# Weight rounding paced through the second stage, x loaded first, and xn stores moved to SP

### What is the reference?

```python
xn = layernorm(x)                       # x: 16 x 2048 x 1024
# Mamba: a second LayerNorm, W_in, a causal convolution of 4 taps, silu,
xs, z = split(layernorm(xn) @ W_in.T); xc = silu(conv(xs))
dt_lo, B, C = split(xc @ W_xp.T); dt = softplus(dt_lo @ W_dt.T + b_dt)
h_t = exp(dt * A) * h_(t-1) + dt * xc * B          # 2048 x 16 states
mamba = xn + ((sum_n h * C + xc * D) * silu(z)) @ W_out.T
# ffn: attention between the 16 heads of a token, then 8 experts weighted by a gate
h = rmsnorm(xn); q = h @ Wq; k, v = split((h @ Wdown) @ Wup)
x1 = xn + softmax(q k / 8) v @ Wo; h2 = rmsnorm(x1)
ffn = x1 + sum_e gate_e * (h2 @ We[e])
out = xn + mamba + ffn
```

### What was edited?

The constants are issued after x, which comes in four row tiles with a semaphore each; POOL begins the rounding of W_in when those have landed, and W_in's units are waited for in pairs rather than fours. The stores of xn and x + xn go from POOL's queue to SP's, one row tile in each of the blocks 3 to 10 of the chunk. The first half of Wq is rounded in quarters in the chunks 2 to 5; its second half and the halves of Wo at the start of stage two. The 20 units of We and W_out are rounded one after every third product of POOL, from product 10 to product 67.

```diff
...
         s_aa = sem("s_aa")
-        s_wc = [sem(f"s_wc{i}") for i in range(4)]
+        s_wc = [sem(f"s_wc{i}") for i in range(8)]
         s_wcs = sem("s_wcs")
         s_wcf = sem("s_wcf")
-        s_wca = sem("s_wca")
+        s_wca = [sem(f"s_wca{i}") for i in range(4)]
         s_wcb = [sem(f"s_wcb{i}") for i in range(5)]
 
+        s_x0 = [sem(f"s_x0{j}") for j in range(4)]
         s_x = [sem(f"s_xld{i}") for i in range(2)]
...
         N_CONST = 19
+        by_half = lambda ap, half: ap.rearrange("p (k m) -> p k m", k=KD)[:, :, half * 512:(half + 1) * 512]
         rows = lambda ap, c: ap[c // 4, (c % 4) * TC:(c % 4 + 1) * TC, :].rearrange("(a p) d -> p a d", p=128)
...
             e.wait_ge(s_bcst, 16 * MC)
-            e.wait_ge(s_xnst, 16 * MC)
-            e.wait_ge(s_sxst, 16 * MC)
+            e.wait_ge(s_xnst, 64 * MC)
+            e.wait_ge(s_sxst, 64 * MC)
             e.wait_ge(s_btok, MC)
...
         def _(e):
+            for j in range(4):
+                e.dma_start(out=x_tm[0][:, j, :], in_=rows(x_h, 0)[:, j, :]).then_inc(s_x0[j], 16)
             c_const = Count(e, s_const)
...
                 if o < ID:
-                    e.wait_ge(s_wc[o // 4], 64)
+                    e.wait_ge(s_wc[o // 2], 32)
                 if o >= 3:
...
 
+            def store_xn(c, j):
+                e.wait_ge(s_xn, 4 * c + j + 1)
+                e.dma_start(out=rows(xn_scr, c)[:, j, :], in_=xn_tm[:, j, :]).then_inc(s_xnst, 16)
+
+            def store_sum(c, j):
+                e.wait_ge(s_sx, 4 * c + j + 1)
+                e.dma_start(out=rows(s1_scr, c)[:, j, :], in_=sx_tm[:, j, :]).then_inc(s_sxst, 16)
+
             def store_bc(c):
...
 
-            load_x(0)
             for o in range(NO):
...
                     load_x(c + 1)
+                if i in (3, 4, 5, 6):
+                    store_xn(c, i - 3)
+                if i in (7, 8, 9, 10):
+                    store_sum(c, i - 7)
                 if i == 6 and c >= 1:
...
             def load_wa(src, half):
-                e.dma_start(out=wa[:], in_=src.rearrange("p (k m) -> p k m", k=KD)[:, :, half * 512:(half + 1) * 512]).then_inc(s_wa, 16)
+                e.dma_start(out=wa[:], in_=by_half(src, half)).then_inc(s_wa, 16)
 
...
                     e.wait_ge(s_qmm, 4 * b + 2)
+                    if b == 0:
+                        e.wait_ge(s_wca[1], 16)
                     load_wa(wq_scr, 1)
...
                     e.wait_ge(s_qmm, 4 * b + 4)
+                    if b == 0:
+                        e.wait_ge(s_wca[2], 16)
                     load_wa(wo_scr, 0)
...
                     e.wait_ge(s_wmm, 4 * b + 2)
+                    if b == 0:
+                        e.wait_ge(s_wca[3], 16)
                     load_wa(wo_scr, 1)
...
             stage_one_done(e)
+            e.wait_ge(s_wcs, 32)
             e.dma_start(out=wdtT, in_=wdt_scr).then_inc(s_dl, 16)
...
                 load_xz(o)
-            e.wait_ge(s_wca, 32)
+            e.wait_ge(s_wca[0], 64)
             load_wa(wq_scr, 0)
...
             def small_rows(c):
+                if c == 0:
+                    e.wait_ge(s_wcs, 32)
                 e.wait_ge(s_xc, ID * (c + 1))
...
             transposed_rows(0)
-            e.wait_ge(s_wcs, 32)
             for o in range(NO):
...
             e.memset(consts_sb[:, 2:3], 1.0).then_inc(s_small, 1)
-            e.wait_ge(s_const, 16 * N_CONST)
-            e.tensor_scalar(bq_sb[:], bq_sb[:], 0.125, None, ALU.mult, ALU.bypass).then_inc(s_small, 1)
-            e.wait_ge(s_aexp, 1)
-            e.tensor_scalar(A_sb[:], A_sb[:], -1.0, None, ALU.mult, ALU.bypass).then_inc(s_small, 1)
-            e.wait_ge(s_small, 5)
 
             def statistics(c, j):
-                if j == 0:
-                    e.wait_ge(s_x[c % 2], 16 * (c // 2 + 1))
+                if c == 0:
+                    e.wait_ge(s_x0[j], 16)
+                elif j == 0:
+                    e.wait_ge(s_x[c % 2], 16 * ((c + 1) // 2))
                 for half in range(2):
...
                 if j == 0 and c >= 1:
-                    e.wait_ge(s_xnst, 16 * c)
+                    e.wait_ge(s_xnst, 64 * c)
                 e.tensor_scalar(xn_tm[:, j, :], x_tm[c % 2][:, j, :], mv[:, j, 0:1], rstd[:, j:j + 1], ALU.subtract, ALU.mult).then_inc(s_xn, 1)
...
                 normed_rows(0, j)
+            e.wait_ge(s_const, 16 * N_CONST)
+            e.tensor_scalar(bq_sb[:], bq_sb[:], 0.125, None, ALU.mult, ALU.bypass).then_inc(s_small, 1)
+            e.wait_ge(s_aexp, 1)
+            e.tensor_scalar(A_sb[:], A_sb[:], -1.0, None, ALU.mult, ALU.bypass).then_inc(s_small, 1)
             for o in range(NO):
...
             aa = Count(e, s_aa)
-            e.wait_ge(s_const, 16 * N_CONST)
-            e.activation(A_sb[:], A_sb[:], AF.Exp, bias=0.0, scale=1.0).then_inc(s_aexp, 1)
-            e.wait_ge(s_small, 5)
+            e.wait_ge(s_small, 3)
 
...
                 rows_for_w_in(0, j)
+            e.wait_ge(s_const, 16 * N_CONST)
+            e.activation(A_sb[:], A_sb[:], AF.Exp, bias=0.0, scale=1.0).then_inc(s_aexp, 1)
             transposed_out(0)
+            e.wait_ge(s_small, 5)
             for o in range(NO):
...
         def _(e):
+            for j in range(4):
+                e.wait_ge(s_x0[j], 16)
             for i in range(ID):
-                e.dma_start(out=win_scr[i], in_=win_h[i]).then_inc(s_wc[i // 4], 16)
+                e.dma_start(out=win_scr[i], in_=win_h[i]).then_inc(s_wc[i // 2], 16)
             e.dma_start(out=wxpT_sb[:].rearrange("p a b -> p (a b)"), in_=wxp_h).then_inc(s_wcs, 16)
...
                     if j == 0 and c >= 1:
-                        e.wait_ge(s_sxst, 16 * c)
+                        e.wait_ge(s_sxst, 64 * c)
                     e.tensor_tensor(sx_tm[:, j, :], x_tm[c % 2][:, j, :], xn_tm[:, j, :], ALU.add).then_inc(s_sx, 1)
...
 
-            def store_rows(c):
-                e.wait_ge(s_xn, 4 * (c + 1))
-                e.dma_start(out=rows(xn_scr, c), in_=xn_tm[:]).then_inc(s_xnst, 16)
-                e.wait_ge(s_sx, 4 * (c + 1))
-                e.dma_start(out=rows(s1_scr, c), in_=sx_tm[:]).then_inc(s_sxst, 16)
-
             sum_rows(0)
-            store_rows(0)
             for o in range(NO):
...
                     sum_rows(c + 1)
-                    store_rows(c + 1)
-                if o == 6 * ID:
-                    e.dma_start(out=wq_scr, in_=wq_h).then_inc(s_wca, 16)
-                    e.dma_start(out=wo_scr, in_=wo_h).then_inc(s_wca, 16)
+                if i == 8 and 2 <= c < 6:
+                    k = 2 * (c - 2)
+                    e.dma_start(out=by_half(wq_scr, 0)[:, k:k + 2, :], in_=by_half(wq_h, 0)[:, k:k + 2, :]).then_inc(s_wca[0], 16)
             store_blocks(NO - 1)
...
 
-            stage_one_done(e)
-            for q in range(20):
+            def round_unit(q):
                 w, half = unit(q)[2:4]
                 e.dma_start(out=we_scr[w, half], in_=we_h[w, half] if w < E else wout_h[w - E, half]).then_inc(s_wcb[q // 4], 16)
+
+            stage_one_done(e)
             u_block(0)
...
                 diagonals(0, p)
+            e.dma_start(out=by_half(wq_scr, 1), in_=by_half(wq_h, 1)).then_inc(s_wca[1], 16)
             for o in range(NG // 16 + 1):
...
                         e.tensor_tensor(prod[v % 2][:], h_q[v % 3][:], Cbc[:, 4 * q:4 * q + 4, :], ALU.mult).then_inc(s_prod, 1)
+                        if v in (3, 7):
+                            half = v // 7
+                            e.dma_start(out=by_half(wo_scr, half), in_=by_half(wo_h, half)).then_inc(s_wca[2 + half], 16)
+                        if v % 3 == 1 and 10 <= v < 70:
+                            round_unit((v - 10) // 3)
                         e.tensor_copy(hstate[:, i, 4 * q:4 * q + 4], h_q[v % 3][:, :, TC - 1:TC].squeeze(2)).then_inc(s_hst, 1)
...
```

### Where does the old version spend its time?

The page is one execution under the profiler, slowest core; times in us unless marked ns, Lnnn a source line. Parts: engine busy times, 40 slices in busy tenths (PEclk is TensorE's granted clock), DMA queues, the critical chain, the costliest instruction groups (busy, mean ns, idle before and its releaser), DMA issues.

```text
span 4573.7 us, 82450 instructions; the slowest of 8 cores (4538.6 to 4573.7 us)
## 1 busy us (share of the span) xinstructions
PE 3498.2 (76%) x24192; PEld 1859.1 (41%) x24192; DVE 3634.4 (79%) x3462; ACT 2668.6 (58%) x5096; POOL 3188.5 (70%) x2016
## 2 busy tenths in 40 slices
PE   0688868017788888888888888888888888888887
PEld 0333323014444444444444444444444444444443
DVE  0666555019898999899899989998999899989981
ACT  0667646018756576666666666666665656566650
POOL 0444434029879788888887888888887977887770
PEclk9998979558789999999999999999999999999999
DMA  8676676972336454546464555646464645464537
GB/s 87 225 256 237 238 209 208 113 118 69 110 126 189 157 178 164 188 145 184 159 190 147 170 180 172 183 153 195 150 189 144 190 156 173 156 192 153 181 136 257
DMA packets 365904, 780.68 MB, mean 171 GB/s; under 512 B 108367, under 2 KB 257487, under 8 KB 323472
## 3 DMA queue, kind: packets, MB, share of 16 engines
q1 hardware_dynamic: 339904, 665.27, 45.7%
q0 software_dynamic: 23008, 101.75, 10.1%
q10 hardware_dynamic: 2560, 8.39, 1.0%
HBM read 691.63 MB, written 143.72 MB: 183 GB/s over the span
## 4 chain that ended last, share of the span: by engine, by line
PE 40%; DVE 21%; issue 16%; ACT 7%; DMA 6%; another core or an unknown queue 4%; POOL 3%; SPq 3%; DVEq 1%; ACTq 0%; POOLq 0%
PE pb L943 16%; DVE h_q L1130 13%; PE pb L721 7%; PE pb L730 5%; DMA z_scr<-z_out 3%; DVE ct L1021 3%; SPq L425 2%; ACT dA L1387 2%; PE F L818 1%; PE G L818 1%; DVE f_pn L1077 1%; POOL diagB L1454 1%; PE G L760 1%; ACT f_pex L1283 1%
## 5 line engine op out<-in xcount | busy, mean ns | idle before, releaser
L1498 POOL TENSOR_TENSOR prod<-h_q,Cbc 128x2048 bf16<-128x2048 bf16 x512 | 2098.5, 4099 | 532.5 <-PE pb L730 452.6
L1130 DVE TENSOR_TENSOR_SCAN h_q<-dA,hstate,pb 128x512 bf16<-128x512 f32 x1536 | 1866.5, 1260 | 121.6 <-PE pb L721 86.3
L1387 ACT ACTIVATE dA<-dt_fm,A_sb 128x512 f32<-128x512 f32 x2048 | 1429.7, 719 | 908.9 <-DVE h_q L1130 901.4
L943 PE MATMUL pb<-f_we,f_h2e 128*128 128x512 bf16 x5120 | 1401.6, 402 | 19.4 <-DMA f_h2e<-yt_scr 14.8
L721 PE MATMUL pb<-diagB,uT 128*128 128x128 bf16 x8192 | 809.2, 228 | 500.9 <-DVE h_q L1130 493.1
L721 PEld LDWEIGHTS pb<-diagB,uT 128*128 128x128 bf16 x8192 | 578.0, 102 | 912.5 <-issue 765.4
L1130 DVE TENSOR_TENSOR_SCAN h_q<-dA,pb 128x512 bf16<-128x512 f32 x512 | 588.8, 1198 | 249.6 <-ACT dA L1387 206.4
L943 PEld LDWEIGHTS pb<-f_we,f_h2e 128*128 128x128 bf16 x5120 | 471.0, 102 | 397.0 <-issue 96.0
L730 PE MATMUL pb<-prod,s_eyebf 128*128 128x512 bf16 x2048 | 549.7, 392 | 12.8 <-POOL prod L1498 12.8
L1021 DVE SCALAR_TENSOR_TENSOR ct<-xs,convw_sb,ct 128x512 f32<-128x512 f32 x384 | 334.0, 871 | 250.0 <-ACT ct L1207 187.6
L1462 POOL TENSOR_TENSOR u_bf<-dt_fm,xc_in 128x512 bf16<-128x512 f32 x128 | 199.0, 1555 | 245.3 <-DMA z_in<-z_scr 184.2
(11 more groups left out here) (149 smaller groups left out, 4043.3 us busy)
## 6 DMA issues: line engine op xcount, KB each, us to landing
f_we<-we_b SPq DMA_DIRECT2D x320, 1024.0 KB, 6.3
win<-win_b SPq DMA_DIRECT2D x128, 512.0 KB, 5.1
f_wa<-wq_b SPq DMA_DIRECT2D x32, 1024.0 KB, 8.7
f_wa<-wo_b SPq DMA_DIRECT2D x32, 1024.0 KB, 8.2
x_tm<-x SPq DMA_DIRECT2D x8, 2048.0 KB, 11.4
xn_scr<-xn_tm POOLq DMA_DIRECT2D x8, 2048.0 KB, 11.2
s_scr<-sx_tm POOLq DMA_DIRECT2D x8, 2048.0 KB, 18.4
z_scr<-z_out POOLq DMA_DIRECT2D x128, 128.0 KB, 4.5
```

What stands on the lines that cost most here:

```text
L943: mm = e.matmul(pb[4 + j][:], h2e[use % 4][:, k, j * 128:(j + 1) * 128], webuf[q % NW][:, k, :], start=(first and k == 0), stop=(last and ...
L1130: e.tensor_tensor_scan(h_q[v % 3][:, n % 4, :], dA[g % ND][:], pb[g % 3][:], 0.0 if c % 4 == 0 else hstate[:, i, n:n + 1], ALU.mult, ALU.a ...
L1387: e.activation(dA[g % ND][:], dt_fm[o % 2][:], AF.Exp, bias=0.0, scale=A_sb[:, i * DS + n:i * DS + n + 1]).then_inc(s_da, 1)
L1498: e.tensor_tensor(prod[v % 2][:], h_q[v % 3][:], Cbc[:, 4 * q:4 * q + 4, :], ALU.mult).then_inc(s_prod, 1)
```

### How fast was the old version?

| what | value |
|---|---|
| time, median of 3 runs | 4581.97 us (4570.98 to 4729.73) |
| profiled execution, its own time | 4575.27 us |
| its span, slowest core | 4573.7 us (cores 4538.6 to 4573.7) |
| busy share PE, DVE, ACT, POOL | 76%, 79%, 58%, 70% |
| share of the chain that ended last: `DMA z_scr<-z_out` | 3% |
| share of that chain: "another core or an unknown queue" | 4% |
| share of that chain: `SPq L425`, the constants | 2% |
| stores of xn and x + xn by POOL's queue, x8 each, 2048 KB | 11.2 us and 18.4 us to landing |
| loads of an expert unit (bfloat16) x320, 1024 KB | 6.3 us to landing |

### Did it help?

New time over old: 0.9526, so faster.

The changed kernel takes 4364.75 us (median; the profiled execution 4371.61 us, its span 4370.1 us) against 4582.89 us before (a median that takes in one run more than the 4581.97 us known ahead); the ratio is 0.9526, with a 95% interval of 0.9488 to 0.9564.

The account below looks back on a forecast made before the run. The prediction took the kernel to wait for DMA, not an engine, at three places: between the stages, at the start and in stage one. Its terms: 4582 - 172 - 30 - 40 + 20 = 4360 us, range 4300 to 4430.

Parts of the forecast that it names:

- the gap between the stages: Between stages one and two: rounding all 20 units fills the DMA engines; without it about 172 us go.
- The price of the rounding in stage two: Stage two: an 8.6 us unit every 21 us fits beside DMA share 0.34; later loads and a wait cost 20 us.
- The wait for the last four units: Stage two: the last four units are issued just before SP waits for them; part of the 20 us charged.
- Stage one: Stage one: z's stores no longer queue behind xn and x + xn, nor Wq and Wo; 40 us over eight chunks.
- The start: Start: x first, statistics about 100 us earlier, but PE needs constants and the first chunk waits for W_in; 30 us.
- The strongest way to no gain: Stage two: scan chain waits out each paced rounding's full 8.6 us, 172 us return, about 4580 us; within 2%: chance 0.04.

### Why was the prediction right, and where its terms were not?

The time, 4364.75 us against a forecast of 4360, was right, and so was the main cause, the gap between the stages. That the sum came so close is luck: stage two cost 60 us more than was charged, and stage one gave 47 us more than was counted.

**The gap between the stages: right, and the main cause.** The prediction said that all 20 units, rounded in one go, filled the DMA engines while stage two's first loads waited, and that 172 us would go. The gap from the end of stage one to POOL's first product fell from 209.0 to 33.1 us, by 176. With the 20 units again rounded at once and all else as changed, it came back to 216.2 us. In the gap of the kernel before, in 830 to 990 us, POOL's queue moved 796 packets and SP's 794, at 2.9 and 0.3 us each: SP's loads had as many packets and a tenth of the time.

**The price of the rounding in stage two: the step that failed.** It said that a unit of 8.6 us every 21 us "fits" into a stretch with a DMA share of 0.34, and charged 20 us. It cost 80 us: POOL's products 1 to 96 went from 598.2 to 677.9 us. With the rounding of the units left out, and other rounded weights of the same size loaded in their place, they took 609.0, so 69 us are the units and 11 the halves of Wq and Wo, for which the prediction charged nothing. The argument counted bandwidth, but what pays is each load's latency and SP's queue: beside a rounding the median landing of a 128 KB xc load rose from 2.3 to 4.8 us, a load of Wq stood in the chain for 29.0 us where it had stood 11.7, and the issuing of the same 192 transfers held SP for 158 us instead of 85 (86 with the units' rounding left out). The wait for the last four units, which the prediction named, was there (20.1 us of SP's time); with a semaphore per unit in place of one for four, 17 us of the 80 went. How the rest divides between late landings and SP's slowed issuing stays open.

**Stage one: right in its mechanism, half its size.** It counted 40 us for z's stores no longer waiting behind the stores of xn and x + xn nor behind Wq and Wo. Stage one fell by 87 us. With the stores of xn and x + xn alone put back on POOL's queue, as whole chunks, it grew by 62 us; with Wq and Wo alone put back into the seventh chunk, by 29. The prediction had the size in hand: 3% of a chain of 4574 us is about 137 us, of which it took 40 without a reason, and in the seventh chunk of the kernel before the chain holds one wait of 48.92 us for a store of z. Nor is such a share all gain: in the slowest core's chain of 0 to 810 us z's stores fell from 19.0% to 3.2% (154 to 26 us), but the loads of W_in rose from 2.4% to 7.8% (19 to 63 us).

**The start: 17 us instead of 30.** The prediction said that PE still needs the constants and that the first chunk then waits for W_in, and it counted 30 us without asking when the constants land. They set the limit: SP's constants went beside W_in's rounding and were held as long as before, so PE began at 121.9 us instead of 140.0, though x was in use at 5 us. With the rounding put off until the constants had landed, these were there at 34 us, but then the loads of W_in were held, and the second chunk began at the same time (197.8 against 196.3 us). In each order of the start that was run, some load waited beside the rounding.

By terms: forecast -172, +20, -30 and -40, which is -222; measured -176, +80, -17 and -87, with -2 for the rest, which is -202 between the profiled executions and -218 between the medians. The strongest way to no gain, that stage two waits out every rounding in full and gives back all 172 us, came to less than half: 80 us, of which 69 are the units'.

### What carries over to other kernels?

A bulk transfer that is queued in one go can leave the small loads of another queue a tenth of the DMA time, as the rounding did here; find which small loads sit beside it, there and where it is moved to, since undoing the pacing alone brought back 183 us of gap and took 74 us out of stage two. Cost such a transfer by what it adds to the landing of each load beside it, and to the time in which the issuing queue is held, and not by the free share of the DMA engines. Where one queue holds both bulk stores and small stores that free buffers, try the bulk in pieces on another queue: here that was worth 62 us of stage one, with the same bytes.

### What did the runs show of the hardware that was not expected?

- Tiny constants are cheap alone and dear beside a rounding: the 19 constants landed by 34 us with no rounding beside them, and by 122 us beside one, though they are under 1 MB. Two of them, of 8 KB each, held SP's issuing for 36.54 and 52.19 us beside the rounding, and for 2.94 and 2.19 us without it. In 830 to 990 us of the kernel before the packets of the two queues counted 796 and 794, as if each waited its turn.
- In the gap of the kernel before, with nine tenths of the DMA time in the rounding from float32 to bfloat16, the DMA engines were busy throughout at 122 GB/s, whereas the first loads of stage two, in 700 to 730 us of the changed kernel, moved up to 410 GB/s in single slices.
